# Graph layers over the own rows on eight cores: first loads merged, two program blocks, unpaced last loads, per-block powers on GpSimd, ScalarE store

### What does this kernel compute?

```python
h = relu(layernorm(x))                      # x: 5120 x 64
u = par_u[0] * par_u[1] * (diag_u[:, None] * h_u @ W_u) + h_u     # 2048 user rows
i = par_i[0] * par_i[1] * (diag_i[:, None] * h_i @ W_i) + h_i     # 3072 item rows
e = concatenate([u, i])
g = adj @ (adj.T @ e)                       # adj: 5120 x 5120
x = x + (g - mean(g)) * rsqrt(var(g) + 1e-5) * ln_gamma + ln_beta + h
# A second, pruned hypergraph layer follows; it adds nothing when no edge
# passes its threshold, which the kernel tests with one flag.
```

### What was edited?

The x operand and the small weights become one input, `x_and_small`, loaded by one DMA ahead of all tiles. A first program block holds only that load, the loads of the first six units (`FIRST` is 6) on SyncE, and the constants on GpSimd; everything else stands in a second block. The wait on the load three before, from unit 48 on, is gone. In the last norm, ScalarE's sum of squares includes one more PSUM column preset to sqrt(64 * eps), GpSimd raises each block's sum to the power -0.5 (with sqrt(64) moved into gamma), and VectorE scales each block while the next is in work; the square root over five blocks, the reciprocal and the Newton step go. ScalarE issues the store. The PSUM banks of panels, edges and the last norm are dealt out anew.

```diff
-GATHER_AT, NEAR = UNITS.index((len(PANELS) - 2, 6 * OB, OB)), 3
+FIRST = sum(used == 0 for _, _, _, used in PLACES)
...
-    PANEL_BANK = (2, 3, 2, 3, 2, 4, 3)
-    HT_BANKS, HW_BANK, EDGE_BANK, TURN_BANKS = (4, 5), 3, 5, (6, 7)
+    PANEL_BANK = (2, 4, 2, 5, 4, 5, 2)
+    HT_BANKS, HW_BANK, EDGE_BANK, TURN_BANKS = (4, 5), 3, 3, (6, 7)
-    H2_BANKS = (0, 1, 2, 6, 7)
+    H2_BANKS = (4, 5, 6, 7, 0)
...
         at_least(sp, tile_used, used)
-        if u >= GATHER_AT:
-            near_slot, _, near_nth, _ = PLACES[u - NEAR]
-            sp.wait_ge(loaded[near_nth][near_slot], LOADED_AT[u - NEAR])
...
+    def sync_first(sp):
+        sp.dma_start(o.x_and_small[:], o.x_v).then_inc(x_loaded, 16)
+        for u in range(FIRST):
+            load_tile(sp, u)
+
     def sync_stream(sp):
-        for u in range(len(UNITS)):
-            if u < PARTS:
-                sp.dma_start(o.x[:, blocks(u), :], o.x_v[:, blocks(u), :]).then_inc(x_loaded[u], 16)
-            if u == 0:
-                sp.dma_start(o.small[:], i["small"]).then_inc(weights, 16)
+        for u in range(FIRST, len(UNITS)):
             load_tile(sp, u)
-        sp.wait_ge(x1_ready, OB)
-        sp.dma_start(k.out_v, o.rest[:]).then_inc(k.first_stored, 16)
+        last_slot, _, last_nth, _ = PLACES[-1]
+        sp.wait_ge(loaded[last_nth][last_slot], LOADED_AT[-1])
...
+    def gpsimd_powers(pool):
+        pool.wait_ge(x_loaded, 16)
+        nc.gpsimd.tensor_scalar(o.gamma, o.gamma, math.sqrt(D), None, ALU.mult).then_inc(gamma_ready, 1)
+        for b in range(OB):
+            pool.wait_ge(h2_squared, b + 1)
+            nc.gpsimd.tensor_tensor(o.h2_inv[:, b:b + 1], o.h2_ssq[:, b:b + 1], o.less_half[:], ALU.pow).then_inc(h2_inv, 1)
...
+        act.wait_ge(eps_set, 2)
         for b in range(OB):
             act.wait_ge(h2_done, b + 1)
-            nc.scalar.activation(o.squares[:, b, :], k.bank(H2_BANKS[b], D), ACT.Square, accum_out=o.h2_ssq[:, b:b + 1])\
+            nc.scalar.activation(o.squares[:, b, :], k.bank(H2_BANKS[b], D + 1), ACT.Square, accum_out=o.h2_ssq[:, b:b + 1])\
               .then_inc(h2_squared, 1)
-        act.wait_ge(h2_squared, OB)
-        nc.scalar.activation(o.h2_sd[:], o.h2_ssq[:], ACT.Sqrt, bias=o.eps[:], scale=1.0 / D).then_inc(h2_root, 1)
+        act.wait_ge(x1_ready, OB)
+        act.dma_start(k.out_v, o.rest[:]).then_inc(k.first_stored, 16)
...
+        def set_eps(first, count):
+            at = H2_BANKS[first] * BANK + D
+            nc.vector.memset(k.ps[:, at:at + (count - 1) * BANK + 1:BANK], math.sqrt(D * LN_EPS)).then_inc(eps_set, 1)
...
+        def scale(b):
+            dve.wait_ge(h2_inv, b + 1)
+            nc.vector.scalar_tensor_tensor(o.rest[:, b, :], o.centred[:, b, :], o.h2_inv[:, b:b + 1], o.rest[:, b, :],
+                                           ALU.mult, ALU.add).then_inc(x1_ready, 1)
         for b in range(OB):
             dve.wait_ge(h2_squared, b + 1)
-            if b == OB - 1:
-                link(nc.vector.tensor_scalar(tmp, ssq[:], 1.0 / D, LN_EPS, ALU.mult, ALU.add))
-                link(nc.vector.reciprocal(inv[:], tmp))
             link(nc.vector.tensor_tensor(o.centred[:, b, :], k.bank(H2_BANKS[b], D), o.gamma, ALU.mult))
-
-        dve.wait_ge(h2_root, 1)
-        link(nc.vector.tensor_tensor(inv[:], sd[:], inv[:], ALU.mult))
-        link(nc.vector.scalar_tensor_tensor(tmp, inv[:], -0.5, sd[:], ALU.mult, ALU.mult))
-        link(nc.vector.scalar_tensor_tensor(inv[:], tmp, 1.5, inv[:], ALU.add, ALU.mult))
-        for b in range(OB):
-            nc.vector.scalar_tensor_tensor(o.rest[:, b, :], o.centred[:, b, :], inv[:, b:b + 1], o.rest[:, b, :],
-                                           ALU.mult, ALU.add).then_inc(x1_ready, 1)
+            if b > 0:
+                scale(b - 1)
+        scale(OB - 1)
...
     with nc.Block() as block:
         @block.sync
         def _(sp):
-            sync_stream(sp)
+            sync_first(sp)
         @block.gpsimd
         def _(pool):
-            gpsimd_stream(pool)
+            gpsimd_constants(pool)
+
+    with nc.Block() as block:
+        @block.sync
+        def _(sp):
+            sync_stream(sp)
+        @block.gpsimd
+        def _(pool):
+            gpsimd_powers(pool)
...
-        one["x_turned"] = by_partition(x, core)
-        one["small"] = np.concatenate([...
+        one["x_and_small"] = np.concatenate([by_partition(x, core).reshape(P, NB * D)]
...
```

More of the change, by code:

```diff
@@ L1596, in __init__ @@
                         for at, cols in zip(PANEL_AT, PANELS)] for c in range(CORES)]
-        self.x_v = i["x_turned"]
+        self.x_v = i["x_and_small"]
         self.ring = [m.new(f"own_ring{r}", [P, TILE]) for r in range(SLOTS)]
@@ L1604, in __init__ @@
         self.emb = m.new("own_emb", [P, NB, D])
-        x_at = m.take(4 * NB * D)
-        self.x = m.at("own_x", x_at, [P, NB, D])
+        x_at = m.take(4 * (NB * D + SMALL))
+        self.x_and_small = m.at("own_x_and_small", x_at, [P, NB * D + SMALL])
+        self.x = self.x_and_small[:, 0:NB * D].rearrange("p (b d) -> p b d", d=D)
         self.h = m.new("own_h", [P, PART, D])
         self.centred = m.new("own_centred", [P, PART, D])
-        self.squares = m.new("own_squares", [P, PART, D])
+        self.squares = m.new("own_squares", [P, PART, D + 1])
         self.h_t = [m.new(f"own_h_t{j}", [D, cols]) for j, cols in enumerate((BANK, (PART - PER) * P))]
@@ L1619, in __init__ @@
         self.centre2 = m.new("own_centre2", [P, 2, D])
-        self.eps = m.new("own_eps", [P, 1])
-        self.small = m.new("own_small", [P, SMALL])
+        self.small = self.x_and_small[:, NB * D:NB * D + SMALL]
         self.w = [self.small[0:D, j * D:(j + 1) * D] for j in range(2)]
@@ L1627, in __init__ @@
         self.mean, self.var, self.root, self.tmp = (m.new(f"own_{n}", [P, NB]) for n in ("mean", "var", "root", "tmp"))
-        self.h2_ssq, self.h2_sd, self.h2_inv = (m.new(f"own_h2_{n}", [P, OB]) for n in ("ssq", "sd", "inv"))
+        self.less_half = m.new("own_less_half", [P, 1])
+        self.h2_ssq, self.h2_inv = (m.new(f"own_h2_{n}", [P, OB]) for n in ("ssq", "inv"))
         self.greatest, self.top = m.new("own_greatest", [P, LATE + 1]), m.new("own_top", [P, 1])
@@ L1640, in own_rows @@
     tile_used = k.sem("own_tile_used")
-    x_loaded, weights = k.sem_list("own_x_loaded", PARTS), k.sem("own_weights_loaded")
+    x_loaded = k.sem("own_x_loaded")
     constants, vector_own = k.sem("own_constants_made"), k.sem("own_vector_own")
@@ L1649, in own_rows @@
     top_ready, top_turned, top_read = k.sem("own_top_ready"), k.sem("own_top_turned"), k.sem("own_top_read")
-    h2_out, h2_done, h2_squared, h2_root = k.sem("own_h2_out"), k.sem("own_h2_done"), k.sem("own_h2_squared"), k.sem("own_h2_root")
-    x1_ready = k.sem("own_x1_ready")
-    PANEL_BANK = (2, 3, 2, 3, 2, 4, 3)
-    HT_BANKS, HW_BANK, EDGE_BANK, TURN_BANKS = (4, 5), 3, 5, (6, 7)
+    h2_out, h2_done, h2_squared, h2_inv = k.sem("own_h2_out"), k.sem("own_h2_done"), k.sem("own_h2_squared"), k.sem("own_h2_inv")
+    x1_ready, eps_set, gamma_ready = k.sem("own_x1_ready"), k.sem("own_eps_set"), k.sem("own_gamma_ready")
+    PANEL_BANK = (2, 4, 2, 5, 4, 5, 2)
+    HT_BANKS, HW_BANK, EDGE_BANK, TURN_BANKS = (4, 5), 3, 3, (6, 7)
     ROW_BANKS, TOP_BANK = (0, 1), EDGE_BANK
-    H2_BANKS = (0, 1, 2, 6, 7)
+    H2_BANKS = (4, 5, 6, 7, 0)
     ROW_COLS = OWN // len(ROW_BANKS)
@@ L1684, in load_tile, with gpsimd_constants @@
         at_least(sp, tile_used, used)
-        if u >= GATHER_AT:
-            near_slot, _, near_nth, _ = PLACES[u - NEAR]
-            sp.wait_ge(loaded[near_nth][near_slot], LOADED_AT[u - NEAR])
         slab, b = first // OB, first % OB
         sp.dma_start(tile(u), o.slab_v[slab][panel][:, b:b + n, :]).then_inc(loaded[nth][slot], 16)
+    def sync_first(sp):
+        sp.dma_start(o.x_and_small[:], o.x_v).then_inc(x_loaded, 16)
+        for u in range(FIRST):
+            load_tile(sp, u)
     def sync_stream(sp):
-        for u in range(len(UNITS)):
-            if u < PARTS:
-                sp.dma_start(o.x[:, blocks(u), :], o.x_v[:, blocks(u), :]).then_inc(x_loaded[u], 16)
-            if u == 0:
-                sp.dma_start(o.small[:], i["small"]).then_inc(weights, 16)
+        for u in range(FIRST, len(UNITS)):
             load_tile(sp, u)
-        sp.wait_ge(x1_ready, OB)
-        sp.dma_start(k.out_v, o.rest[:]).then_inc(k.first_stored, 16)
-    def gpsimd_stream(pool):
+        last_slot, _, last_nth, _ = PLACES[-1]
+        sp.wait_ge(loaded[last_nth][last_slot], LOADED_AT[-1])
+    def gpsimd_constants(pool):
         link = Chain(pool, constants)
@@ L1707, in gpsimd_stream @@
         link(nc.gpsimd.memset(o.fold[:], 0.0))
-        link(nc.gpsimd.memset(o.eps[:], LN_EPS))
+        link(nc.gpsimd.memset(o.less_half[:], -0.5))
         for tensor, base, cols in ((o.ident, 0, P), (o.fold, 0, D), (o.fold, -D, D)):
@@ L1794, in norm @@
```

(44 more changed lines are left out.)

### Where does the old version spend its time?

How to read it: one execution, slowest core, us unless ns; L and a number is a source line. 1 busy time by engine, 2 the same in 40 slices (tenths; PEclk the granted TensorE clock), 3 DMA queues, 4 the chain that set the end, 5 groups by cost and what they waited for, 6 DMA issues and landing times.

```text
span 332.7 us, 3362 instructions; the slowest of 8 cores (328.9 to 332.7 us)
## 1 busy us (share of the span) xinstructions
PE 274.2 (82%) x1431; PEld 128.8 (39%) x1431; DVE 74.5 (22%) x149; ACT 43.7 (13%) x99; POOL 2.5 (1%) x15
## 2 busy tenths in 40 slices
PE   0579999998899876689977786999668999998983
PEld 0435444443533222173422224533222444555552
DVE  4631676617006000000700000034000006000004
ACT  1214111100600000051000003400000421000002
POOL 3000000000000000000000000000000000000000
PEclk9999999997999997959999896899997999999997
DMA  6999999999999999999999999999999999988950
GB/s 158 342 347 323 348 337 345 339 341 330 342 350 340 352 337 337 345 352 344 345 332 347 345 342 335 330 349 350 347 342 336 337 344 336 334 315 243 318 175 22
DMA packets 9809, 106.72 MB, mean 321 GB/s; under 512 B 1088, under 2 KB 2368, under 8 KB 4544
## 3 DMA queue, kind: packets, MB, share of 16 engines
q1 hardware_dynamic: 9792, 106.49, 94.7%
HBM read 106.32 MB, written 0.16 MB: 320 GB/s over the span
## 4 chain that ended last, share of the span: by engine, by line
PE 53%; DMA 38%; DVE 4%; ACT 3%; issue 1%; SPq 0%; DVEq 0%; ACTq 0%
PE ps L1926 36%; DMA own_ring<-slab 35%; PE ps L1913 8%; PE ps L1903 3%; DMA own_x<-x_turned 3%; ACT own_turned L1731 2%; PE ps L1954 2%; PE ps L1940 1%; DVE own_h L1816 1%; DVE own_emb L1818 1%; PE ps L2006 1%; PE ps L1943 1%; ACT own_wide L1739 0%; PE ps L1894 0%; DVE own_rest L1885 0%
## 5 line engine op out<-in xcount | busy, mean ns | idle before, releaser
L1926 PE MATMUL ps<-own_ring,own_emb 128*64 128x512 f32 (+1 forms) x880 | 194.9, 579 | 30.2 <-DMA own_ring<-slab 24.4
L1926 PEld LDWEIGHTS ps<-own_ring,own_emb 128*64 128x64 f32 x880 | 65.9, 141 | 138.1 <-issue 89.8
L1913 PE MATMUL ps<-own_ident,own_ring 128*128 128x128 f32 x200 | 36.0, 336 | 21.4 <-DMA own_ring<-slab 16.1
L1786 DVE COPY own_edge<-ps 128x512 f32<-128x512 f32 (+2 forms) x7 | 3.8, 539 | 199.8 <-PE ps L1940 170.4
L1913 PEld LDWEIGHTS ps<-own_ident,own_ring 128*128 128x128 f32 x200 | 27.1, 170 | 33.6 <-issue 12.8
L1731 ACT ACTIVATE own_turned<-ps 128x512 f32<-128x512 f32 (+1 forms) x55 | 29.0, 557 | 29.6 <-PE ps L1913 29.6
L1739 ACT ACTIVATE own_wide<-ps 128x512 f32<-128x512 f32 (+1 forms) x7 | 3.8, 537 | 201.8 <-PE ps L1926 201.8
L1838 DVE TENSOR_REDUCE own_greatest<-own_turned 128x1 f32<-128x5120 f32 x5 | 27.4, 5477 | 5.4 <-ACT own_turned L1731 5.4
L1954 PE MATMUL ps<-own_turned,own_edge 128*64 128x320 f32 x152 | 26.5, 434 | 0.0
L1954 PEld LDWEIGHTS ps<-own_turned,own_edge 128*64 128x64 f32 x152 | 12.8, 137 | 12.9 <-issue 8.4
L1903 PEld LDWEIGHTS ps<-own_small,own_h_t 64*128 64x128 f32 x80 | 10.5, 205 | 6.8 <-issue 6.8
(11 more groups left out here) (52 smaller groups left out, 47.4 us busy)
## 6 DMA issues: line engine op xcount, KB each, us to landing
own_ring<-slab SPq DMA_DIRECT2D x31, 2560.0 KB, 30.0
own_ring<-slab SPq DMA_DIRECT2D x8, 1280.0 KB, 31.7
own_ring<-slab SPq DMA_DIRECT2D x15, 640.0 KB, 7.2
own_ring<-slab SPq DMA_DIRECT2D x1, 1536.0 KB, 12.7
own_x<-x_turned SPq DMA_DIRECT2D x8, 160.0 KB, 21.9
own_ring<-slab SPq DMA_DIRECT2D x1, 1024.0 KB, 8.2
own_ring<-slab SPq DMA_DIRECT2D x1, 384.0 KB, 6.2
own_ring<-slab SPq DMA_DIRECT2D x1, 256.0 KB, 3.7
```

What stands on the lines that cost most here:

```text
L1913: done = nc.tensor.transpose(k.bank(TURN_BANKS[n % 2], P, m * P), tile(u)[:, at, c:c + P], o.ident[:])
L1926: done = nc.tensor.matmul(k.bank(PANEL_BANK[panel], cols, rows=slice(D * half, D * half + D)), o.emb[:, b, :], tile(u)[:, at, q * cols:(q ...
```

### What were the times without the change?

| what | value |
|---|---|
| time, median of 3 runs | 334.16 us (333.93 to 334.73) |
| the profiled execution: its own time | 334.61 us |
| its span, slowest core | 332.7 us (cores 328.9 to 332.7) |
| TensorE busy | 274.2 us (82%) |
| VectorE, ScalarE, GpSimd busy | 74.5, 43.7, 2.5 us |
| DMA: moved, mean rate | 106.72 MB, 321 GB/s |
| DMA packets under 2 KB | 2368 of 9809 |
| first VectorE instruction of the norm starts | 3.61 us |
| first matmul starts | 10.07 us |
| the last unit has landed, its matmuls start | 320.90 us |
| last matmul on loaded tiles ends; squares of the last norm begin | 323.37 us; 325.57 us |

### What did the forecast say?

The prediction took the transfer stream to bound the kernel, with unused DMA time only at both ends. From 334.2 us it took 1.5 (start), 1.2 (last loads) and 1.5 (last norm): 330.0 us, range 327.3 to 332.8.

### What happened to the run time?

The kernel now needs 1.1% less time.

| | before | changed |
|---|---|---|
| time, median of 10 runs each on one chip | 334.80 us (333.93 to 336.32) | 331.19 us (330.62 to 332.30) |
| ratio to before | 1 | 0.9887 (95% interval 0.9865 to 0.9908) |
| profiled execution: its own time; its span | 334.61 us; 332.7 us | 331.33 us; 329.5 us |

The change makes the kernel 1.1% faster, 3.6 us by the medians. The profiles of all eight cores split that. The last two rows are differences taken core by core.

A forecast was written before the change was run, and what follows sets the result against it.

The forecast's parts named there:

- What bounds the kernel: Whole kernel: the transfer stream bounds it at 344 GB/s; only the first ten and last thirty microseconds leave DMA time unused.
- The start: First ten microseconds: x and weights as one load with long rows win back most of 2.3 us, counted as 1.5 us.
- The freed loads: Last ten loads, pacing wait removed: 1.2 us counted of 1.9 us of DMA time, as one DMA engine may lag.
- The last norm: Last sum of squares to store's issue: 2.5 us shrinks to about 0.9 us, 1.5 us gained, all on the path.
- ScalarE's store: Final store, issued by ScalarE: should cost what SyncE's does, so nothing was charged.
- the block boundary: Start: it holds the other engines until about when norm 0's data lands; the ring has slack, so nothing was charged.

### Why was the prediction right in its time and wrong in one of its three terms?

The prediction was 330.0 us, 4.2 us below before, against a measured gain of 3.6 us (331.19 us; ratio 0.9887, 0.9865 to 0.9908). The direction and the range held, but the parts were off on both sides and cancelled, so the closeness of the sum is in part luck. The gain has two causes: the freed last loads, probably the larger, and the new last norm. With the pacing of the last ten loads put back the changed kernel kept only 0.4% of its 1.1% (0.9958 of before), and with the old last norm put back it kept 0.7% (0.9929). Those two losses, 0.7% and 0.4%, make up the whole gain; their intervals overlap, so their order is not shown. Counted from the kernel before, the freed loads are 0.4% and leave about 0.3% to all the rest. And the gain is there only because the second program block keeps GpSimd from a stall at the end: with the two blocks joined the time was that of before (0.9996).

- **What bounds the kernel.** The prediction said that the stream of transfers does, with unused DMA time only at both ends. That held: the sums of the fifth of seven column panels are ready at 295.5 us before and 296.0 us after, and all the gain arises behind them.
- **The start, 1.5 us forecast: this step failed.** It said that x and the weights in one load with long rows would win back missing stream time. The first ten microseconds moved 210 instead of 186 GB/s on core 0, but the fifth panel came no earlier. The merged load landed 6.5 to 8.8 us after its issue, depending on the core, not in the estimated 4.3 us. Its first packet moved 1.0 to 1.1 us after the issue, no tile packet moved before 5.8 us, and its 16 parts landed up to 2.6 us apart. The first panel came 4.1 us late, and the ring absorbed that by the second panel. The start was never timed alone without a stall at the end. The nearest pair is the changed kernel with the old norm (0.9929, 0.9904 to 0.9953) and the kernel before with its loads freed and no stall (0.9959, 0.9927 to 0.9991): they differ by the start, the store's engine and the PSUM banks, and by 0.3% or 1.0 us of time, which their intervals do not tell from zero. Their last sums are ready at 319.7 and 319.6 us. The span of the median core, as a mean over the timed executions, was 1.8 and 1.5 us below before. That leaves about 0.3 us to the three together, where 1.5 us were counted for the start alone.
- **The freed loads, 1.2 us forecast: counted low.** The prediction halved the gap because one lagging DMA engine might have none to fill. The loads measured 2.4 us in the changed kernel (an estimate from both intervals is 1.3 to 3.4 us); alone in the kernel before, with ten waits on loads long landed in place of the real ones, they measured 0.4% or 1.4 us (0.9959, 0.9927 to 0.9991). The time between the medians of the fifth and the last panel's sums fell from 26.5 to 24.2 us, but it stayed at 24.0 us in the one profiled execution with the pacing put back; what speaks there for the pacing is the timed runs. TensorE is busy for all of 300 to 310 us on core 0 of the changed kernel.
- **The last norm, 1.5 us forecast.** The stretch from the last sum of squares to the store's issue fell from 2.50 to 1.33 us, 1.2 us, and the old norm put back cost 1.4 us (0.3 to 2.5 us by the same estimate). The mechanism was right. One power took 0.55 us, not the estimated 0.4 us, so on five of eight cores the queue of powers ended the norm.
- **ScalarE's store, no cost forecast.** From the store to the end it is 2.69 us, against 2.62 us with SyncE's store.
- **What the prediction did not see.** It took the block boundary for a small cost at the start, whereas it keeps the gain. With the two blocks joined the kernel measured 334.18 us against 333.85 us of before (0.9996), although its last sums were ready 3 us earlier than before. GpSimd's branch over the second layer, whose code is skipped here, then took 3.5 us instead of 0.5 us. The reading that fits is that the code behind the branch had not been fetched. Taking the pacing waits out of the kernel before made it 0.7% slower in the same way: SyncE's branch took 3.47 us. With ten waits on loads that had long landed in their place it was 0.4% faster, and the branch took 0.52 us. So for SyncE it is shown that ten instructions that hold nothing back decide the stall. That it is the fetch is supported by an 8 KB instruction packet, which moves ahead of the branch in the kernels without the stall and not before it in the one with it. The length alone is not the rule: SyncE did not stall with 86, 80, 70 or 68 records up to its last branch and did with 76. For GpSimd it is shown that the second block avoids the stall, and that sixteen more instructions do not; what in the block does it stays open.

### What carries over to other kernels?

When a wait or an instruction goes and the end comes later, look at each engine's last branch before blaming the work: an engine whose program changed by a few instructions or lost a block boundary can lose 3 to 4 us there, and a shorter program is not always the one that does. Measure a change in parts along marks that both kernels share, since two parts of opposite sign can hide in one time. Merging the small loads in front of the full stream bought no time that could be told from zero here, while the first consumer had to wait 4.8 us longer, 8.4 instead of 3.6 us.

### What did the runs show of the hardware?

- A branch that stalled took 3.30 to 3.94 us on SyncE and 2.85 to 4.46 us on GpSimd, over all cores, against 0.44 to 0.61 us on all engines otherwise; two such stalls at once cost at most 0.4 us more than one (ends of 6.10 and 5.69 us).
- Whether SyncE stalled was decided by ten instructions that wait for nothing: ends of 5.99 and 2.60 us. Nor was it the length alone: SyncE did not stall with 86, 80, 70 or 68 records up to the branch, and did with 76.
- A power over 128 x 1 elements took 0.55 us on GpSimd, against 0.17 to 0.19 us for a VectorE instruction on 128 x 5.
- One load of 1430 KB issued first, with six tile loads right behind it, took 6.5 to 8.8 us to land over the cores, though no packet of the tiles moved before 5.8 us.
